# A graph layer with a mixture of experts: expert tiles ordered by the part of their expert that they end, and a smaller last piece in the list stage

### What is the reference?

```python
logits = tokens.astype(jnp.float32) @ router_w.astype(jnp.float32).T
probs = jax.nn.softmax(logits, axis=-1)
rw, re = jax.lax.top_k(probs, TOP_K)                  # TOP_K = 2
rw = rw / jnp.maximum(rw.sum(-1, keepdims=True), 1e-12)
combine = jnp.zeros((N, E), tokens.dtype).at[jnp.arange(N)[:, None], re].set(rw)
out = tokens
for e in range(E):                                    # E = 8
    h = jax.nn.gelu(tokens @ w1[e] + b1[e], approximate=False)
    y = h @ w2[e] + b2[e]
    out = out + combine[:, e:e + 1] * y
```

### What was edited?

The key of a tile becomes (rank + 1) / (tiles of its expert), scaled by 4096 and turned into an integer, times 8, plus the expert's number. The size of the tile's own expert is summed from the differences of neighbouring tile counts. In the list stage the last of the four pieces, 13 pairs of node tiles (25 node tiles), is cut into 9 and 4 pairs.

```diff
-        SHIFTED, COUNTED, CAST, KEYED, PLACED = 3, 18, 19, 35, 40
+        SHIFTED, COUNTED, CAST, KEYED, PLACED = 3, 18, 19, 38, 43
+        FINE = 4096.0
+        assert NT * (NT - 1) < FINE and 8 * FINE * NEXP < 2 ** 24
...
-                v.tensor_scalar(weight[:, :], tiles[:, :], -float(NEXP), 1.0, ALU.mult, ALU.add)
+                v.tensor_tensor(weight[:, 0:NEXP - 1], tiles[:, 1:NEXP], tiles[:, 0:NEXP - 1], ALU.subtract)
                 link(v.tensor_scalar(ge[:, :], tend[:, 0:NEXP - 1], number[:, 0:1], None, ALU.is_le))
-                link(v.tensor_tensor(gw[:, :], ge[:, :], weight[:, 0:NEXP - 1], ALU.mult))
+                v.tensor_tensor(gw[:, :], ge[:, :], tiles[:, 0:NEXP - 1], ALU.mult)
+                link(v.tensor_tensor(gs[:, :], ge[:, :], weight[:, 0:NEXP - 1], ALU.mult))
                 v.tensor_reduce(own_e[:, :], ge[:, :], AX.X, ALU.add)
-                link(v.tensor_reduce(own[:, :], gw[:, :], AX.X, ALU.add))
-                link(v.scalar_tensor_tensor(own[:, :], number[:, 0:1], float(NEXP), own[:, :], ALU.mult, ALU.add))
+                v.tensor_reduce(own[:, :], gw[:, :], AX.X, ALU.add)
+                link(v.tensor_reduce(size[:, :], gs[:, :], AX.X, ALU.add))
+                v.scalar_tensor_tensor(own[:, :], number[:, 0:1], 1.0, own[:, :], ALU.add, ALU.subtract)
+                link(v.tensor_scalar(size[:, :], size[:, :], tiles[:, 0:1], 1.0, ALU.add, ALU.max))
+                link(v.reciprocal(size[:, :], size[:, :]))
+                link(v.tensor_scalar(own_i[:, :], own[:, :], size[:, 0:1], FINE, ALU.mult, ALU.mult))
+                link(v.scalar_tensor_tensor(own[:, :], own_i[:, :], float(NEXP), own_e[:, :], ALU.mult, ALU.add))
                 link(v.tensor_scalar(part[:, :], ident[:, 0:NXT], own[:, 0:1], None, ALU.mult))
...
-    PIECES = [(k, a, b) for k in range(2) for a, b in ((0, T2 // 2), (T2 // 2, T2))]
+    PIECES = [(0, 0, T2 // 2), (0, T2 // 2, T2), (1, 0, T2 // 2), (1, T2 // 2, T2 - 4), (1, T2 - 4, T2)]
```

More of the change, by code:

```diff
@@ L1880, in route_block @@
         part = st.sb("part", [P, NXT])
+        gs = st.sb("gs", [P, NEXP - 1])
         own = st.sb("own", [P, 1])
         own_e = st.sb("own_e", [P, 1])
+        own_i = st.sb("own_i", [P, 1], I32)
+        size = st.sb("size", [P, 1])
         at = st.sb("at", [P, 1])
```

### What did one profiled run look like?

One profiled execution on the slowest core, in us unless ns is written; L12 is line 12 of the kernel. 1 busy time (PEld: TensorE's weight loads), 2 busy tenths in 40 slices (PEclk: granted clock), 3 DMA queues, 4 the chain that ended last, 5 costly groups with the idle time before them and its releaser, 6 DMA issues. The chain is left out here.

```text
span 1927.3 us, 33811 instructions
## 1 busy us (share of the span) xinstructions
PE 1763.2 (91%) x10571; PEld 1529.3 (79%) x10571; DVE 1391.8 (72%) x3010; ACT 1089.8 (57%) x3267; POOL 1241.7 (64%) x1270
## 2 busy tenths in 40 slices
PE   5778799999999999999999999999999954999894
PEld 2467689987988898888988988898899943887773
DVE  6889798988897889788979888988667757010113
ACT  5533365565556555655565556555666633777663
POOL 1100577777777777777777777777777601777773
PEclk9879799999999999999999999999999976999997
DMA  7623433343334333333333333333444421344557
GB/s 249 207 88 124 154 94 108 103 121 105 109 109 121 99 113 107 117 99 112 110 117 101 113 110 118 99 112 110 122 138 137 133 80 61 103 145 133 163 163 233
DMA packets 133407, 237.96 MB, mean 123 GB/s; under 512 B 26915, under 2 KB 84040, under 8 KB 133228
## 3 DMA queue, kind: packets, MB, share of 16 engines
q0 software_dynamic: 59584, 161.78, 27.6%
q1 hardware_dynamic: 67200, 67.57, 11.1%
q10 hardware_dynamic: 6444, 6.40, 0.9%
HBM read 197.24 MB, written 39.37 MB: 123 GB/s over the span
## 5 line engine op out<-in xcount | busy, mean ns | idle before, releaser
L272 POOL DMA_INDIRECT bins_G<-xn_scratch,bins_row_i x621 | 614.8, 990 | 206.1 <-issue 177.9
L272 POOL DMA_INDIRECT bins_xg<-xn_scratch,bins_row_i x408 | 401.3, 984 | 128.1 <-issue 117.0
L1380 ACT COPY edge_A<-edge_ap 128x384 f32<-128x384 f32 x343 | 164.4, 479 | 547.8 <-PE edge_ap L1327 547.8
L1389 ACT ACTIVATE edge_weighted<-edge_hots,bins_scale 128x128 f32<-128x128 bf16 x1029 | 337.7, 394 | 9.2 <-DVE edge_row_hots L1450 9.2
L1393 ACT ACTIVATE edge_weighted<-edge_hots,bins_scale 128x128 f32<-128x128 bf16 x1029 | 333.7, 389 | 0.0
L1351 PE MATMUL edge_op<-bins_G,edge_weighted 128*128 128x256 f32 x1242 | 313.5, 389 | 13.5 <-DMA bins_G<-xn_scratch,bins_row_i 11.8
L1327 PEld LDWEIGHTS edge_ap<-edge_weighted,edge_row_hots 128*128 128x128 f32 x2058 | 284.6, 192 | 21.9 <-issue 4.0
L1327 PE MATMUL edge_ap<-edge_weighted,edge_row_hots 128*128 128x128 f32 x2058 | 286.3, 275 | 3.7 <-ACT edge_weighted L1389 3.7
L1356 PE MATMUL edge_op<-bins_win,edge_A 128*128 128x256 f32 x1176 | 286.6, 380 | 0.0
L1351 PEld LDWEIGHTS edge_op<-bins_G,edge_weighted 128*128 128x128 f32 x1242 | 220.4, 191 | 41.6 <-issue 9.5
L1356 PEld LDWEIGHTS edge_op<-bins_win,edge_A 128*128 128x128 f32 x1176 | 224.1, 191 | 30.7
(11 more groups left out here) (356 smaller groups left out, 2457.0 us busy)
## 6 DMA issues: line engine op xcount, KB each, us to landing
exp_ys<-ys_scratch SPq DMA_DIRECT2D x12, 1024.0 KB, 6.1
bins_G<-xn_scratch,bins_row_i POOLq DMA_INDIRECT x621
bins_xg<-xn_scratch,bins_row_i POOLq DMA_INDIRECT x408
ln_xin<-in_x SPq DMA_DIRECT2D x12, 512.0 KB, 5.4
xn_scratch<-ln_xnb ACTq DMA_DIRECT2D x12, 512.0 KB, 6.4
xnT_scratch<-ln_xT SPq DMA_DIRECT2D x12, 512.0 KB, 6.9
bins_xg<-xn_scratch SPq DMA_DIRECT2D x12, 512.0 KB, 3.9
all_xn<-in_x SPq DMA_DIRECT2D x12, 512.0 KB
```

The lines of the kernel that those rows point to most:

```text
L272: pool.indirect_dma_start(out=self.G[t % self.AHEAD][:, i, :], out_offset=None, in_=xn_dram, in_offset=bass.IndirectOffsetOnAxis(ap=self.r ...
L1380: nc.scalar.copy(A[:, j, :, :].rearrange("p c s -> p (c s)"), ap[j][:, :]).then_inc(a_kept, 1)
L1389: last = nc.scalar.activation(weighted[:, t % 2, i, :], hots[:, t % 2, i // 2, :, i % 2], ACT.Copy, scale=scale[q % 2][:, b, i:i + 1])
```

### How long did it take before?

| | before |
|---|---|
| time, median of 3 runs | 1923.97 us (1922.28 to 1927.39) |
| profiled execution, its own time | 1929.03 us |
| its span | 1927.3 us |
| TensorE busy | 1763.2 us (91%) |
| VectorE busy | 1391.8 us (72%) |
| ScalarE busy | 1089.8 us (57%) |
| GpSimd busy | 1241.7 us (64%) |
| mean granted TensorE clock | 0.958 |

### What happened to the run time?

About level: a run takes 0.47% less time than it did.

| | before | after |
|---|---|---|
| time, median | 1923.97 us (1922.28 to 1927.39, 5 runs) | 1915.45 us (1914.05 to 1916.98, 5 runs) |
| ratio to before, 95% interval | | 0.9953 (0.9942 to 0.9963) |
| profiled execution, its span | 1927.3 us | 1915.3 us |
| TensorE busy | 1763.2 us | 1757.2 us |
| VectorE busy | 1391.8 us | 1393.0 us |

The change takes 8.5 us by the medians and 9.0 us, 0.47%, by the ratio. The two profiled spans differ by 12.0 us; 2.4 us of that lie ahead of the first changed instruction, so they are not the change's.

The account below looks back on a forecast made before the run. It took GpSimd's issue of gathers and scatters and, near the end, TensorE to bound the kernel once the expert stage runs. 1923.97 - 9.1 (end) - 0.7 (list stage 1.6 less, key 0.9 more) = about 1914.2 us, range 1909 to 1919.

Parts of the forecast that it names:

- both halves: End of the expert stage: all experts' tiles advance together and the spare tiles go last; end at 1918.2, 9.1 us earlier.
- three spare tiles: Expert stage: of 105 tiles, 101 or 102 are real, so about 3 are spare and now go last.
- one spare tile more or less: End of the expert stage: it would move the forecast time by 2 to 2.5 us.
- the pace of the tiles: Expert stage: GpSimd's gathers and scatters and, near the end, TensorE bound it; neither changes its tile count.
- The landing with the issue of the load: Behind the last real tile's scatter, issued near 1898.95 us: 4.2 us for it to land.
- the load: Behind the landing of the last real tile's scatter: about 5.8 us for the group load.
- The sums: Behind the last group load: 3.4 + 1.0 us for the sums of the last groups.
- The step that failed: Expert stage: groups 0 to 10 summed and stored while tiles run; only groups 11 and 12 need the last real tiles.
- The key's price: Where the key is computed: three more linked operations and three loose ones at about 0.16 to 0.2 us, 0.9 us in all.
- The list stage: VectorE's 3.55 us wait for the last piece's matmuls: 7 node tiles instead of 25 there give 1.6 us less.
- The way to no gain: Expert stage: order less even than thought, or loads collide with gathers and lower TensorE's clock; then about 1922 us.

Follow-up runs that it names:

- the changed kernel's second trace: The changed kernel run once more, unaltered, as the base for two runs beside it: 0.9954 (0.9941 to 0.9967) of the kernel before, median 1917.45 us.

### Why was the prediction right?

The prediction was 1914.2 us in a range of 1909 to 1919; 1915.45 us were measured.

**The main cause.** The kernel is 8.5 us faster because, when the last real tile's results land, only groups 11 and 12 are still to be loaded, and because that last tile is the 102nd and not the 105th. Ordered by rank, the experts with 22 and 17 tiles run behind, and the node groups 7 to 12 all become ready in the last 15 tiles. The rows show both halves: from the tokens to the scatter of the last real tile 271.4 us instead of 276.6, and from the last group loads to the end 17.0 us instead of 19.9, with 3.8 MB instead of 6.6 MB to move from the scatter of tile 102 on. The new key alone takes 6.3 us off (4.2 to 8.5). The key and the list stage together are 1.4 us shorter in the profiled executions.

**Right: both halves are needed.** With the spare tiles last and the order still by rank (and the smaller list piece in it) the ratio was 0.9992, no gain beyond that of the piece: the load behind the last real tile left 9.8 us after its scatter instead of 3.5, behind the loads of other groups. With the order by part but a real tile last, 4.6 us of the gain were lost; 4.2 us for three scatters and 0.2 for one more operation had been worked out before that run.

**Right: three spare tiles; too dear: each of them.** The prediction took 101 or 102 real tiles from 12,500 pairs and eight half-empty ends; the routing gives 102. It priced one spare tile more or less at 2 to 2.5 us. Before the change the last three scatters left within 4.74 us, 1.6 us a tile, and with the order by part a real tile in the last place cost 4.6 us for three. At the end the gathers are over, and the scatters left 1.3 to 2.2 us apart.

**Right in sum, with terms that were off.** It left the pace of the tiles as it was, and rightly: from the tokens to the scatter of tile 102 it is 271.8 us before and 271.4 after. From the issue of that scatter to the end the prediction counted 19.2 us, and the profiled execution had 20.5. The landing with the issue of the load took 3.5 us instead of 4.2, the load 6.3 instead of 5.8. The sums took 4.4 us as counted, but the last one waited 1.8 us for the store of group 9, which no term had.

**The step that failed.** The prediction said that groups 0 to 10 would be summed and stored while tiles still run. They are summed then, or nearly: the sum of group 10 ends at 1899.0 us, when the last of the three spare tiles' scatters leaves. But the stores of groups 9 and 10 stand behind the last loads in SyncE's program and leave at 1899.58 us and later. To move them earlier brought nothing that the timing shows: with the store of group 9 alone put ahead the ratio was 0.9952, as it crossed the landing of the last real tile, and with all stores one group earlier 0.9956. The wait had a second cause, not foreseen: the 106 rows of the last group go over about 2 of the 16 DMA engines (47 GB/s at a share of 0.14), and what is queued with them is late. With these rows moved as 96 and 10 the last sum waits no more, it is 13.8 us instead of 17.0 from the load of group 11 to the end, and the ratio is 0.9930 (0.9916 to 0.9943), 4.4 us less than the changed kernel's; with the stores one group earlier as well it is 0.9940, 2.5 us less.

**The key's price was right.** 0.9 us were counted for its added operations; from its first comparison to the key's last product it is 1.82 us instead of 0.91.

**The list stage was mis-sized.** 1.6 us less were counted for a last piece of 7 node tiles instead of 25, and 2.28 are seen, in the trace with both parts (28.48 instead of 30.76 us from the key's last product, `part`, to VectorE's read of the matmuls' result, `list_low`) and in that with the smaller piece alone: VectorE's wait fell from 3.55 to 0.94 us, and the fifth piece costs VectorE 0.33 us. A part of this is TensorE's clock. Before, the last 25 matmuls took 3.45 us, and the granted TensorE clock fell within them, from 0.92 (1622 to 1624 us) to 0.50, its lower level of 1.2 GHz (1624 to 1626 us), after TensorE had stood idle 2.46 us before them. With the piece cut, TensorE idles 1.04 us before the same 25 matmuls, does them in 2.58 us, and in this trace the clock stays at 1.00. These are the windows that show it, before:

```profile
1622.00:1624.00 2.00, 1.67 (x16) 1.62 (x17) 0.27 (x1) 0.00 (x0) 0.00 (x0) 0.92 0.03 8
1624.00:1626.00 2.00, 1.78 (x11) 1.17 (x8) 0.18 (x1) 0.00 (x0) 0.00 (x0) 0.50 0.00 0
```

and after:

```profile
1619.40:1622.10 2.70, 2.58 (x25) 2.23 (x25) 1.73 (x5) 1.00 (x1) 0.00 (x0) 1.00 0.03 6
```

The seventh number (after the five busy times) is the clock. The 0.87 us by which the 25 matmuls are shorter would, taken off the 2.28, leave an estimated 1.4 us, near the 1.6 counted. But the clock does not always stay up with the smaller piece. In the changed kernel's second trace it fell one batch earlier (0.50 from 1617.6 to 1619.6 us, in 24 matmuls that had followed an idle stretch of 1.99 us), and `part` to `list_low` took 28.94 us; of the twelve traces with the smaller piece seven have 28.48 or 28.49 us and five 28.80 to 28.95. Idle time alone does not tell when it falls: in four of those seven the clock stayed up through an idle stretch of as much as 1.99 or 2.00 us. What brings it down is open. Timed alone, the smaller piece gave 1.3 us, from 3.1 less to 0.4 more, so that its gain is seen in the traces and not shown by the timing.

**The way to no gain did not come.** The prediction's worst case was uneven readiness, or loads colliding with gathers. TensorE's waits for gathered tiles in the stage were 7.7 us in 5 cases, against 10.2 us in 6. And with the tiles ordered by the part at which they begin, which shifts the middle groups by up to 7 tiles and leaves the end, the ratio was 0.9958, against 0.9954 for the changed kernel beside it, and from the tokens to the scatter of tile 102 it was 271.6 us against 271.5.

### What carries over to other kernels?

When work is gathered in one order and given out in another, ask for each consumer which producer it waits for last: the order should make the consumers ready evenly, and padding should run last. Only both together paid here; padding last without the even order brought nothing, and the even order without it about half. At the end of a kernel, look at each transfer's rate: one of an awkward number of rows, as 106 here, can run on few DMA engines and hold up what is queued with it.

### What did the runs show that had not been expected?

- A transfer of 106 rows ran at 47 to 50 GB/s, 0.13 to 0.14 of the DMA engines. To cut it into 96 and 10 rows was worth 4.4 us of 1915 by the ratios and 3.3 us in the trace. Only 1.3 of these are its own last store; the neighbours in the queue gained as well: the large store issued just behind the narrow load took 10.07 us to land, and at most 7.7 with the load cut.
- SyncE needs some 5 us to read eight numbers into registers (5.0 to 5.6 us from a load to the next instruction of its queue), and its queue issues nothing in that time. Taken out of the way where groups are bunched, it gave 3.3 us.
- A second large store sent beside another, into a gap of its own queue, delayed the landing of the scatter that the end waits for: the last loads left 4.8 and 4.9 us behind it in two traces, against 3.3 to 3.6 in seven. That gave the gain of the earlier store back.
- The start of the first changed instruction lay between 1590.0 and 1596.6 us in the profiled executions of kernels that are alike up to there. Spans of single profiles can't be compared to better than that; stretches between marks can.
